# First attention in blocks of one head: four slots each, heads in the order 0,1,1,0, scores eight slots behind the maxima

## The diff under test

A block is now four slots of one head: the maxima of 512 queries of that head. A unit is two blocks; the order of the heads is 0,1 in even units and 1,0 in odd ones, so that along the kernel it is 0,1,1,0,0,1,1,0. The maxima are split and transposed per block instead of per unit, with one shift, one PSUM bank and one ScalarE copy for each, 32 of them. Scores run 8 slots behind the maxima, two blocks, where the other head is at work. The probability buffers are 20: 12 for the first block of a unit, 8 for the second. The value products keep their order and grouping and start at the same slot, 14; those of the last unit come two parts to a slot. The last normalisation ("z") comes four slots earlier, and the filler products stand in slots 4 to 7.

```diff
-        PROBS = 12
-        probs = [rb(f"a_p{i}", [P, BANK]) for i in range(PROBS)]
+        FIRST_HOMES, SECOND_HOMES = 12, 8
+        probs = [rb(f"a_p{i}", [P, BANK]) for i in range(FIRST_HOMES)]
...
-        mx = [rb(f"a_mx{i}", [P, QT, UH, PARTS]) for i in range(2)]
+        mx = [rb(f"a_mx{i}", [P, QT, PARTS]) for i in range(2)]
...
+        probs += [rb(f"a_p{i}", [P, BANK]) for i in range(FIRST_HOMES, FIRST_HOMES + SECOND_HOMES)]
...
-        FILLED, FILL = (4, 6, 8, 9, 10), 2 * P
+        FILLED, FILL = (4, 5, 6, 7), 2 * P
...
-        LEAD, PVLAG, BEGIN = PER + 3, 3, -2
+        BLOCKS = UH * len(UNITS)
+        LEAD, BEGIN = 2 * QT, -2
+        PV0 = LEAD + QT + 2
         END = SLOTS + LEAD + 22
+
+        def head_of(b):
+
+            u, turn = divmod(b, UH)
+            return u, turn ^ (u % 2)
+
+        def tile_of(u, hh, kt):
+
+            return TPB * (UH * u + (hh ^ (u % 2))) + kt
+
+        def home(t):
+
+            b, kt = divmod(t, TPB)
+            n = TPB * (b // UH) + kt
+            return (FIRST_HOMES + n % SECOND_HOMES, n - SECOND_HOMES) if b % UH else (n % FIRST_HOMES, n - FIRST_HOMES)
+
+        VALUES = {}
+        for u in range(len(UNITS)):
+            for k in range(ROUNDS_PV):
+                for part in range(2):
+                    slot = PER * u + PV0 + (k if u == len(UNITS) - 1 else 2 * k + part)
+                    if not u % 2 and not k:
+                        slot = PER * u + PV0 + 1
+                    VALUES.setdefault(slot, []).append((ROUNDS_PV * u + k, part))
...
-        for u in range(len(UNITS)):
-            at(soon, PER * (u + 1) + 1, "shift", u)
-            if u % 2:
-                i = u // 2
-                late = (2 * PER if i < len(UNITS) // 2 - 3 else PER if i < len(UNITS) // 2 - 2 else
-                        1 if i < len(UNITS) // 2 - 1 else 0)
-                at(later, PER * (u + 1) + LEAD + PVLAG + late, "z", i)
+        for n in range(BLOCKS):
+            at(soon, QT * (n + 1) + 1, "shift", n)
+        for i in range(len(UNITS) // 2):
+            late = (2 * PER if i < len(UNITS) // 2 - 3 else PER if i < len(UNITS) // 2 - 2 else
+                    1 if i < len(UNITS) // 2 - 1 else -ROUNDS_PV)
+            at(later, 2 * PER * (i + 1) + PV0 + late, "z", i)
...
             def score(t):
-                u, r = divmod(t, 2 * PER)
-                hh, kt = r % STRIPS // SPLIT, r // STRIPS * SPLIT + r % SPLIT
+                n, kt = divmod(t, TPB)
+                u, hh = head_of(n)
                 g, rows = UNITS[u][0], rows_of(UNITS[u][0], hh)
                 out = open_soon(("s", t))
 
-                if hh:
-                    pe.wait_ge(a_act, sturn["shift", u] + 1)
-                else:
-                    pe.wait_ge(a_tail, u + 1)
+                pe.wait_ge(a_act, sturn["shift", n] + 1)
...
                 if 0 <= m < SLOTS:
-                    u, r = divmod(m, PER)
+                    n, qt = divmod(m, QT)
+                    u, hh = head_of(n)
                     g, half = UNITS[u]
-                    qt, hh = divmod(r, UH)
...
                         for q in range(QT):
-                            for hh in range(UH):
-                                row = hh * ROWS + MAXIMA
-                                done = mm(out[row:row + PARTS, q * P:(q + 1) * P], mx_high[u % 2][:, q, hh, :],
-                                          identr[:, :], start=True, stop=True)
+                            done = mm(out[row:row + PARTS, q * P:(q + 1) * P], mx_high[n % 2][:, q, :], identr[:, :],
+                                      start=True, stop=True)
...
-                c, part = divmod(slot - LEAD - PVLAG, 2)
-                if 0 <= c < len(UNITS) * ROUNDS_PV:
+                for c, part in VALUES.get(slot, ()):
                     values(c, part)
...
-                        g, half = UNITS[use[1]]
-                        for hh in range(UH):
-                            rows = slice(hh * ROWS + MAXIMA, hh * ROWS + MAXIMA + PARTS)
-                            done = act.copy(qrows[g][rows, half * BANK:(half + 1) * BANK], out[rows, :])
-                            done.then_inc((a_tail, a_act)[hh], 1)
+                        u, hh = head_of(use[1])
+                        g, half = UNITS[u]
+                        rows = slice(hh * ROWS + MAXIMA, hh * ROWS + MAXIMA + PARTS)
+                        act.copy(qrows[g][rows, half * BANK:(half + 1) * BANK], out[rows, :]).then_inc(a_act, 1)
...
-        def split_maxima(gp, u):
-
-            cells, high = mx[u % 2], mx_high[u % 2]
-            gp.wait_ge(a_dve, lturn["max", PER * (u + 1) - 1] + 1)
+        def split_maxima(gp, n):
+
+            cells, high = mx[n % 2], mx_high[n % 2]
+            gp.wait_ge(a_dve, lturn["max", QT * (n + 1) - 1] + 1)
...
             for u in range(len(UNITS)):
-                split_maxima(gp, u)
+                for n in range(UH):
+                    split_maxima(gp, UH * u + n)
```

More of the change, by code:

```diff
@@ L173, in program @@
         vaug = [rb(f"a_v{b}", [P, TPB, H0, 3 * CELLS]) for b in range(NB)]
-        PROBS = 12
-        probs = [rb(f"a_p{i}", [P, BANK]) for i in range(PROBS)]
+        FIRST_HOMES, SECOND_HOMES = 12, 8
+        probs = [rb(f"a_p{i}", [P, BANK]) for i in range(FIRST_HOMES)]
         oT = [rb(f"a_oT{i}", [P, BANK]) for i in range(2)]
-        mx = [rb(f"a_mx{i}", [P, QT, UH, PARTS]) for i in range(2)]
-        mx_high = [m[:, :, :, :].bitcast(BF16).rearrange("p q h (c b) -> p q h c b", b=2)[:, :, :, :, 1] for m in mx]
+        mx = [rb(f"a_mx{i}", [P, QT, PARTS]) for i in range(2)]
+        mx_high = [m[:, :, :].bitcast(BF16).rearrange("p q (c b) -> p q c b", b=2)[:, :, :, 1] for m in mx]
         rden = rb("a_rden", [P, QT, 2 * UH])
         zT = [rb("a_zT", [P, BANK])]
+        probs += [rb(f"a_p{i}", [P, BANK]) for i in range(FIRST_HOMES, FIRST_HOMES + SECOND_HOMES)]
         UNITS = [(0, 0), (0, 1)] + [(pair, half) for half in range(HALVES) for pair in range(1, NP)]
@@ L224, in program @@
             at(soon, (5, 7)[i], "v", 0, i)
-        over = PER * (FIRST_HALF + 4) + LEAD + PVLAG + 3
+        over = PER * (FIRST_HALF + 4) + PV0 + 3
         at(soon, over, "zT", 0, 0)
@@ L254, in program @@
         a_soon, a_later, a_pv = sem("a_soon"), sem("a_later"), sem("a_pv")
-        a_act, a_oT, a_identr, a_tail = sem("a_act"), sem("a_oT"), sem("a_identr"), sem("a_tail")
+        a_act, a_oT, a_identr = sem("a_act"), sem("a_oT"), sem("a_identr")
         a_dve, a_qk, a_neg, a_zero = sem("a_dve"), sem("a_qk"), sem("a_neg"), sem("a_zero")
@@ L317, in values @@
                 for i in range(STRIPS):
-                    t = STRIPS * c + i
                     hh, kt = i // SPLIT, k0 * SPLIT + i % SPLIT
-                    row = i * STRIP
+                    t, row = tile_of(u, hh, kt), i * STRIP
                     pe.wait_ge(a_act, sturn["s", t] + 1)
                     done = mm(bank[7][row:row + 2 * CELLS, cols], v[:, kt, UNITS[u][0] * UH + hh, :],
-                              probs[t % PROBS][:, cols], start=(not second and k0 == 0 and part == 0),
+                              probs[home(t)[0]][:, cols], start=(not second and k0 == 0 and part == 0),
                               stop=(second and k0 == ROUNDS_PV - 1 and part == 1))
@@ L401, in tensor_a @@
                     elif kind == "shift":
-                        u = use[1]
+                        n = use[1]
+                        row = head_of(n)[1] * ROWS + MAXIMA
                         out = open_soon(use)
                         pe.wait_ge(a_identr, 1)
-                        pe.wait_ge(a_neg, u + 1)
+                        pe.wait_ge(a_neg, n + 1)
                         for q in range(QT):
-                            for hh in range(UH):
-                                row = hh * ROWS + MAXIMA
-                                done = mm(out[row:row + PARTS, q * P:(q + 1) * P], mx_high[u % 2][:, q, hh, :],
-                                          identr[:, :], start=True, stop=True)
+                            done = mm(out[row:row + PARTS, q * P:(q + 1) * P], mx_high[n % 2][:, q, :], identr[:, :],
+                                      start=True, stop=True)
                         done.then_inc(a_soon, 1)
@@ L467, in scalar_a @@
                         t = use[1]
-                        if t >= PROBS:
-                            ac.wait_ge(a_pv, t - PROBS + 1)
-                        act.activation(probs[t % PROBS][:, :], out, ACTF.Exp,
+                        place, before = home(t)
+                        if before >= 0:
+                            ac.wait_ge(a_pv, STRIPS * (before // SPLIT + 1))
+                        act.activation(probs[place][:, :], out, ACTF.Exp,
                                        scale=1.0 / float(DH0) ** 0.5).then_inc(a_act, 1)
@@ L508, in scalar_a @@
                              rest[i % 2][:, :]).then_inc(a_mid, 1)
-                u, r = divmod(slot - LEAD - PVLAG - 1, PER)
```

(19 more changed lines are left out.)

## What the kernel has to compute

```python
DH = D // H                      # D = 128, H = 16
scale = 1.0 / np.sqrt(DH)
q = (x @ Wq).reshape(n, s, H, DH)   # s = 1024
k = (x @ Wk).reshape(n, s, H, DH)
v = (x @ Wv).reshape(n, s, H, DH)
attn = jnp.einsum('nqhd,nkhd->nqkh', q, k) * scale
attn = jax.nn.softmax(attn, axis=-2)
z = jnp.einsum('nqkh,nkhd->nqhd', attn, v).reshape(n, s, d)
return x + z @ Wout
...
```

## The kernel as it stood

| what | value |
|---|---|
| median of 3 runs | 464.02 us (463.82 to 466.12) |
| profiled execution, its own time | 464.62 us |
| its span on the slowest core | 462.8 us (cores 459.7 to 462.8) |
| PE busy | 428.0 us (92%) |
| DVE busy | 382.1 us (83%) |
| ACT busy | 367.2 us (79%) |
| POOL busy | 192.2 us (42%) |
| L568, VectorE's maxima, x128 | 150.1 us busy, mean 1217 ns, 14.6 us idle before them |
| L471, ScalarE's exponentials, x256 | 136.1 us busy, mean 598 ns, 12.4 us idle before them |
| L323, value products, x1024 | 82.4 us busy, mean 385 ns |
| L340 and L357, score products and products for the maxima, x256 each | 82.8 and 80.0 us busy |

### One profiled run, no edit

One profiled execution on the slowest core, in us unless ns is written; L12 is line 12 of the kernel. 1 busy time (PEld: TensorE's weight loads), 2 busy tenths in 40 slices (PEclk: granted clock), 3 DMA queues, 4 the chain that ended last, 5 costly groups with the idle time before them and its releaser, 6 DMA issues.

```text
span 462.8 us, 11007 instructions; the slowest of 8 cores (459.7 to 462.8 us)
## 1 busy us (share of the span) xinstructions
PE 428.0 (92%) x4168; PEld 255.0 (55%) x4168; DVE 382.1 (83%) x774; ACT 367.2 (79%) x818; POOL 192.2 (42%) x233
## 2 busy tenths in 40 slices
PE   4989999999999999999788999999998988999996
PEld 2443223232323332346456777788776877777996
DVE  2699999999999988757789999999999976786442
ACT  3649999999999989766757999999998897357452
POOL 0520000011111111276888888888788844211000
PEclk9999999999999999999999999999999999999999
DMA  8345883200000000003111101333440000000000
GB/s 200 84 147 189 225 269 89 67 1 1 2 2 1 1 2 1 2 0 81 35 24 25 24 13 51 101 115 115 115 116 23 13 1 2 1 0 2 1 8 6
DMA packets 21324, 24.99 MB, mean 54 GB/s; under 512 B 4980, under 2 KB 13984, under 8 KB 20860
## 3 DMA queue, kind: packets, MB, share of 16 engines
q1 hardware_dynamic: 20840, 24.09, 18.6%
q10 hardware_dynamic: 432, 0.20, 0.2%
HBM read 17.47 MB, written 3.80 MB: 46 GB/s over the span
## 4 chain that ended last, share of the span: by engine, by line
PE 39%; POOL 27%; issue 13%; ACT 9%; DVE 8%; DMA 1%; POOLq 0%; SPq 0%; ACTq 0%; DVEq 0%
PE psum L323 10%; PE psum L357 9%; POOL b_ss L1325 8%; POOL b_r L1313 7%; POOL b_p L1305 6%; DVE a_mx L568 4%; ACT a_p L471 4%; POOL b_r L1340 3%; PE psum L340 2%; ACT a_q L499 2%; PE psum L433 2%; PE psum L1662 2%; POOL stat L1300 2%; PE psum L1675 2%; DMA x<-in_x 1%
## 5 line engine op out<-in xcount | busy, mean ns | idle before, releaser
L568 DVE TENSOR_REDUCE a_mx<-psum 128x1 f32<-128x1024 f32 x128 | 150.1, 1217 | 14.6 <-PE psum L357 13.5
L471 ACT ACTIVATE a_p<-psum 128x512 f32<-128x512 f32 x256 | 136.1, 598 | 12.4 <-PE psum L340 10.2
L340 PE MATMUL psum<-a_q,a_k 51*128 51x512 bf16 (+1 forms) x256 | 82.8, 391 | 3.1 <-ACT a_p L471 3.0
L323 PE MATMUL psum<-a_p,a_v 128*18 128x256 f32 x1024 | 82.4, 385 | 0.7 <-ACT a_oT L515 0.7
L357 PE MATMUL psum<-a_k,a_q 51*128 51x512 bf16 (+1 forms) x256 | 80.0, 390 | 1.4 <-DVE a_mx L568 1.4
L1055 ACT ACTIVATE b_p<-b_p,b_mx,b_ss 128x128 f32<-128x128 f32 x128 | 61.7, 484 | 3.5 <-POOL b_mx L1333 3.3
L625 POOL TENSOR_TENSOR a_mx<-a_mx 128x8 f32<-128x8 f32 x16 | 3.3, 203 | 141.4 <-DVE a_mx L568 141.4
L357 PEld LDWEIGHTS psum<-a_k,a_q 51*128 51x128 bf16 (+1 forms) x256 | 18.0, 105 | 55.5 <-DVE a_mx L568 30.0
L1325 POOL TENSOR_TENSOR b_ss<-b_ss,minus_half 128x16 f32<-128x16 f32 x16 | 46.7, 2917 | 2.1 <-DVE b_ss L1167 1.4
L1305 POOL TENSOR_TENSOR b_p<-b_p,b_rd 128x512 f32<-128x512 f32 x32 | 33.2, 1040 | 23.0 <-DVE b_rd L1217 23.0
L1313 POOL TENSOR_TENSOR b_r<-b_t 128x512 f32<-128x512 f32 x32 | 40.7, 1272 | 4.8 <-DVE b_t L1136 4.8
(11 more groups left out here) (228 smaller groups left out, 918.1 us busy)
## 6 DMA issues: line engine op xcount, KB each, us to landing
b_va<-b_v SPq DMA_DIRECT2D x30, 128.0 KB, 2.3
b_rot<-in_c_rot SPq DMA_DIRECT2D x2, 1024.0 KB, 11.6
b_kT<-in_fc_w SPq DMA_DIRECT2D x8, 256.0 KB, 3.5
a_k<-a_spread SPq DMA_DIRECT2D x7, 256.0 KB, 5.3
a_q<-a_spread SPq DMA_DIRECT2D x7, 256.0 KB, 5.6
a_spread<-a_split SPq DMA_DIRECT2D x12, 128.0 KB
b_wqkv<-in_wqkv SPq DMA_DIRECT2D x2, 768.0 KB
a_spread<-a_split SPq DMA_DIRECT2D x12, 96.0 KB
```

Of the source, the lines that this page charges most:

```text
L323: done = mm(bank[7][row:row + 2 * CELLS, cols], v[:, kt, UNITS[u][0] * UH + hh, :], probs[t % PROBS][:, cols], start=(not second and k0 == ...
L340: mm(out, krows[g][rows, kt * P:(kt + 1) * P], qrows[g][rows, q0:q0 + BANK], start=True, stop=True).then_inc(a_soon, 1)
L471: act.activation(probs[t % PROBS][:, :], out, ACTF.Exp, scale=1.0 / float(DH0) ** 0.5).then_inc(a_act, 1)
L568: vec.reduce_max(mx[u % 2][:, qt, hh, 0:1], psum[:, 2 * (k % 2):2 * (k % 2) + 2, :].rearrange("p a k -> p (a k)"), AXX).then_inc(a_dve, 1)
```

## On the chip

Slower: a run takes 0.56% more time than it did.

Over 20 runs the changed kernel took 466.99 us (median), the kernel before 464.70 us. The ratio is 1.0056, with a 95% interval of 1.0032 to 1.008: it is slower by about 0.6%, where 458.0 us had been predicted. Medians here are over all runs of a kernel, while the ratios leave out slow ones: four of the kernel before at 488 to 506 us, and seven of the nine upper times of the changed kernel, so that 1.0056 is rather too small. In each of the nine, one or two cores took 469.1 to 471.5 us; in the eleven no core took more than 465.0 us.

What follows compares the result with a forecast made beforehand. VectorE was taken to set the pace in the first attention's middle, TensorE behind the last maximum. Pauses 5 us plus tail 1.6 us made 6.6 us, less a little: 464.0 - 6 = 458.0 us, 8 times in 10 within 453.0 to 463.0.

Steps and rivals of the forecast that it cites:

- scores eight slots behind the maxima: Ramp and tail: eight instead of eleven moves three score steps from tail to ramp, where TensorE has room; 1.6 us gained.
- the 6.0 us that had been counted on: Whole kernel: 5 us from pauses plus 1.6 us from the tail, less a little for the later phase; 464.0 to 458.0 us.
- The pauses of the middle: VectorE's maxima: 0.45 us per unit behind two copies together; single copies swallowed, at most 7.2 us gained, 5 us counted.
- The tail: Behind the last maximum, TensorE runs slot after slot; three score steps of 0.54 us leave, 1.6 us gained.
- The way to slower that was named: Middle: the shift's round trip sets the pause, 32 times instead of 16; 469.6 us; slower by over 0.5% given 0.10.

## Looking back

### Why the prediction was wrong

**The main cause is the first shift, which the change moves from slot 9 to slot 5.** The prediction held that scores eight slots behind the maxima take work from the tail and put it into the ramp, the first slots, where TensorE has room, and it put the cost of this at nothing. That step failed: on core 0 the maximum of slot 8 started 20.72 us behind the first maximum instead of 12.29 us, 8.43 us later. The prediction looked at TensorE's room only and not at who must deliver ahead of the first score: GpSimd splits the maxima, and it does so behind its splitting of the query and key rows, which ends at about 24 us. TensorE came to the shift at 20.7 us and stood 3.56 us. That GpSimd would be late stood in the trace of the kernel before, on its timeline of core 0, which the prediction did not use:

```profile
21.99 2.27 POOL L643 TENSOR_TENSOR a_split<-a_rest,a_split 128x512 bf16<-128x512 f32 x2
26.34 0.20 POOL L625 TENSOR_TENSOR a_mx<-a_mx 128x8 f32<-128x8 f32 x1 [2.08 <-DVE a_mx L568]
```

GpSimd was free for maxima from 24.26 us; there it waited 2.08 us for them, since a unit of eight slots had to be complete. TensorE had done its products of slot 5 by 21.2 us there, 3 us before GpSimd was free.

**The stand cost more than its length.** Behind the 3.56 us TensorE was granted half its clock, 1.2 instead of 2.4 GHz, for 3.4 to 13.7 us, by core. With 2.43 us of the stand filled by products whose result nobody uses, the clock stayed at full up to slot 8 and slot 8 started 16.4 us behind the first maximum instead of 20.7; with the shift two slots later it started at 13.04 us. On core 0 that is 3.36 us for the wait and 4.32 us for the clock. The Trainium skill, "TensorE: Matmul & The Clock Gate", section "What's actually happening", says that the clock is set by how busy TensorE has been of late; the fall agrees: 0.01 us of work in 3.50 us on core 0, then a granted clock of 0.50. Why it stayed low over the next 9.30 us, with TensorE busy for 9.23 us of them, is open.

**A second low clock makes the upper group of times.** The copy of the value bank now falls into the same slot as a shift's copy, and in slot 127, the last with a maximum, TensorE stands 0.72 us behind the two. In seven of 24 cores profiled with this stand in place the clock was then halved for 3.4 to 20.5 us, and one such core of eight sets the time: the slowest core of the profiled execution, at 471.2 us against 461.3 to 463.8 us, had the half clock for 20.5 us there. The other eight upper runs have no trace; in all nine the cores at 469.1 to 471.5 us had a mean clock of 0.970 to 0.978, every other core of the twenty runs one of 0.981 or more. With one filler product in that slot, none of 16 cores had it. The changed kernel with that filler alone took 464.2 to 466.0 us in ten runs, where it had taken 471.9 to 473.5 us in nine of twenty. That the stand raises the chance of the low clock is shown by this; why it comes on one core and not on the next is open. The Trainium skill, same page, section "A second HAM failure mode: psum-queue depth-cycling", tells of a kernel whose frequent short stands between groups of products, as it cycles through PSUM banks, let the clock go up and down. The wait here is one for a PSUM bank, too, and the effect of the filler agrees, but here it is a single stand of 0.72 us between stretches of dense work.

**The price of each.** With the shift of block 0 two slots later and slot 127 filled, the kernel took 459.74 us, 0.9891 (0.9858 to 0.9925) of the kernel before. With slot 127 filled alone it took 465.78 us, 1.0027 (1.0015 to 1.004). So the early first shift is worth 6.0 us and alone turns the gain into a small loss. With the first shift later alone, the ratio was 0.9977 (0.9931 to 1.0024): in its profiled execution the cores without a low clock in the tail took 454.3 to 456.6 us and the slowest, with one, 464.6 us. With both mended, 4.2 us (463.94 to 459.74 us) of the 6.0 us that had been counted on are there.

**The pauses of the middle: right in size, the cause shown only in part.** The prediction put the pause of 0.45 us per unit down to two copies in a row in ScalarE's queue, and counted 5 us for one copy per block instead. Two units took 20.12 us instead of 20.83, and from slot 8 to slot 127 the changed kernel was 4.5 us faster on core 0. That each copy's place matters is shown by the run with every second one two slots later (21.50 us for two units), but there the scores also wait for the copy, so the share of the spacing alone is not shown.

**The tail: right in size.** 1.6 us had been counted for three score steps that leave it; from slot 127 to the last residual sum the changed kernel was 1.8 us faster on core 0. No run takes the score steps apart from the rest of the tail.

**The way to slower that was named was not the one that came.** It had 32 pauses instead of 16 in the middle, at 469.6 us; the middle has fewer pauses. What came was a dependency of the first block, once, and the clock behind it, and then the stand in slot 127.

### What to carry to other kernels

When a change shortens the distance between a producer and its consumer, follow the first use through every engine of the chain, not only the steady state: at the start an engine that is otherwise 42% busy can be the last to deliver. Price a stand of TensorE by the clock behind it as well as by its length, and compare the granted clock and span of every core, since the slowest core makes the time. Where two events of different periods are placed by slot, check whether a new period lets them fall together.

### What the runs showed of the hardware that was not expected

- The same stand of 3.54 to 3.56 us was followed by a low clock of 3.4, 10.2 or 13.7 us on different cores of one execution, and slot 8 started 18.07 to 21.36 us behind the first maximum.
- A low clock of 3.4 or 6.8 us also began at 30.4 to 33.2 us on five of the 32 cores profiled without the full stand at the first shift, where TensorE had not stood for more than 1.11 us. The kernel before had none there. Its cause is open; it made the slowest core, 457.9 us against at most 456.3 us, in the kernel with both places mended.
- A stand of 0.72 us between stretches of dense work was followed by the half clock on some cores and not on others (7 of 24), for 3.4 to 20.5 us, with TensorE busy for 20.50 of 20.50 us in one of them. A stand of the same length at 54 to 64 us, in the same executions, was followed by none. What tells the two apart was not tried.
